# Edge arrays laid out by lane, and a sort that swaps weights and data, in a four-layer graph kernel

## The diff under test

The host hands the edge arrays over padded and transposed, so that edge 128t+p lies in lane p at column t, and `pay` is kept word by word (8 words of 784 columns) in SBUF. The copies read it there, in blocks of 36 tiles, one for each window; a later window overwrites what an earlier one wrote past its end. `by_dst` shrinks from 8 words to 4. The bf16 words for the sort are made in `route` and stay in SBUF. In the sort's permutation the rank one-hots become the weights, in two halves, and the words (5 x 26 columns, the 26th unused) the moving data; the turning back of the result goes.

```diff
+SC = 14
+LT = -(-E // (P * 2 * SC)) * 2 * SC
-        pay = sb("pay", [EP, EC, D_WORDS])
+        pay = sb("pay", [P, D_WORDS, LT + J])
+        of = lambda word: pay[:, word, 0:LT]
...
-                c.step(eng.memset(pay[:, :, :], 0.0))
-                c.step(eng.tensor_copy(pay[:, :, D_SRC], raw["src"][:, :]))
-                c.step(eng.tensor_copy(pay[:, :, D_LOC], raw["dst"][:, :]))
...
+            @block.scalar
+            def _(eng):
+                eng.wait_ge(s_ids, 48)
+                eng.activation(of(D_LOC), raw["dst"][:, :], ACT.Copy).then_inc(s_cast, 1)
+                eng.activation(of(D_SRC), raw["src"][:, :], ACT.Copy).then_inc(s_cast, 1)
...
-            def copy_tiles(eng, first, last):
-                eng.wait_ge(s_raw, 16)
-                regs = [eng.alloc_register(f"tile_{k.uid()}") for _ in range(COPIES)]
-                with eng.Fori(first // COPIES, last // COPIES) as i:
-                    eng.load(regs, tile_of[0:1, bass.ds(i * COPIES, COPIES)])
-                    for j, r in enumerate(regs):
-                        tile = eng.snap(r, min_val=0, max_val=LT)
...
-                eng.dma_start(by_tile[:, :, :], listed.rearrange("(t p) c -> p t c", p=P)).then_inc(s_raw, 16)
+            def copy_tiles(eng):
+                regs = [eng.alloc_register(f"tile_{k.uid()}") for _ in range(2)]
+                c = Count(eng, s_copy)
+                for w in range(NW):
+                    eng.load(regs[0:1], k.first_tile[0:1, w:w + 1])
+                    eng.load(regs[1:2], base_tile[0:1, w:w + 1])
+                    first = eng.snap(regs[0], min_val=0, max_val=LT)
+                    to = eng.snap(regs[1], min_val=0, max_val=NT)
+                    c.step(eng.tensor_copy(k.by_dst[:, bass.ds(to, J), 0:D_T16 + 1].rearrange("p t c -> p c t"),
+                                           pay[:, 0:D_T16 + 1, bass.ds(first, J)]))
...
+                eng.activation(k.words[:, 2, 0:LT, :], of(D_W).unsqueeze(2).to_broadcast([P, LT, 2]), ACT.Copy).then_inc(s_left, 1)
+                (words 0 and 1, the bins and word 3 alike on ScalarE; the remainder and word 4 on DVE)
                 norm_scalar(eng)
-                copy_tiles(eng, DVE_TILES, DVE_TILES + ACT_TILES)
...
-                c.step(eng.tensor_scalar(inside[:, :], loc, 0.0, None, ALU.is_ge))
-                (and three more operations that zero the weights of edges outside the window)
...  sort_bins
-            eng.dma_start(by_tile[:, :, :], k.listed.rearrange("(t p) c -> p t c", p=P)).then_inc(s_raw, 16)
-                eng.tensor_tensor(word[:, w % 2, :, :, :], hot[:, w % 3, :, :].unsqueeze(1).to_broadcast([P, WORDS, NW, J]),
-                                  words[:, :, bass.ds(first, J)].unsqueeze(2).to_broadcast([P, WORDS, NW, J]),
-                                  ALU.mult).then_inc(s_word, 1)
+                c.step(eng.tensor_tensor(in_pairs(hot_j[:, w % 2, :, :]), every(window_j, J),
+                                         own_bin[:, :, :].unsqueeze(2).to_broadcast([P, J, (NW + 1) // 2, 2]), ALU.is_equal))
+                for a in range(WORDS):
+                    eng.tensor_tensor(in_pairs(word[:, w % 2, :, a, :]), in_pairs(hot_j[:, w % 2, :, :]),
+                                      words[:, a, bass.ds(first, J), :].unsqueeze(2).to_broadcast([P, J, (NW + 1) // 2, 2]),
+                                      ALU.mult).then_inc(s_word, 1)
...
-                        last = eng.matmul(k.ps[0:M, PERM + w % 2, 0:SLOT],
-                                          word[:, w % 2, :, :, j].rearrange("p a s -> p (a s)"),
-                                          place[:, n % 3, i, :], start=j == 0, stop=j == J - 1)
+                        for half in range(2):
+                            last = eng.matmul(k.ps[:, PERM + half * 2 + w % 2, 0:M], place[:, n % 3, i, half * P:(half + 1) * P],
+                                              word[:, w % 2, j, :, :].rearrange("p a s -> p (a s)"), start=j == 0, stop=j == J - 1)
-                if w >= 1:
-                    turn_out(w - 1)
```

More of the change, by code:

```diff
@@ L27 @@
 NQUADS = -(-((E + NW * (P - 1)) // P) // QUAD)
-NTP = NT + QUAD * NQ0
+J = 36
+NTP = NT + J
 T4, T16 = 4, 16
@@ L152, in route @@
     k.first_tile, k.fit = k.sb("first_tile", [1, NW], I32), k.sb("fit", [P, 1])
-    routed = nc.dram_tensor("routed", [P * NT, D_WORDS], F32, kind="Internal").ap()
+    routed = nc.dram_tensor("routed", [P * (NT + LT), D_ROW], F32, kind="Internal").ap()
+    k.fits = k.sb("fits", [1, 1], I32)
+    k.edges = ExitStack()
+    k.words = k.sb("edge_words", [P, WORDS, LT + J, 2], BF16, k.edges)
+    k.bins = k.sb("edge_bin", [P, LT + J], F16, k.edges)
     own = ExitStack()
@@ L156, in route @@
         sb = lambda name, shape, dt=F32: k.sb(name, shape, dt, own)
-        pay = sb("pay", [EP, EC, D_WORDS])
[L158 to L163, removed]
+        pay = sb("pay", [P, D_WORDS, LT + J])
+        of = lambda word: pay[:, word, 0:LT]
+        win_i = sb("win_i", [P, LT], I32)
+        win = sb("win", [P, LT])
+        eq, cum, part = sb("eq", [P, LT]), sb("cum", [P, LT]), sb("part", [P, LT])
+        unit = sb("unit", [P, LT])
+        place = sb("place", [P, LT])
+        dest = sb("dest", [P, LT], I32)
+        left_over = sb("left_over", [P, LT])
         total = sb("total", [P, P])
@@ L181, in route @@
-        stage_w = sb("stage_w", [EP, 2, SC, D_WORDS])
-        early = own.enter_context(ExitStack())
[L183 to L189, removed]
@@ L190, in route @@
-        kind, bit, part_i = raw["rel"], win_i, dest
+        spans, twice = sb("spans", [P, NW]), sb("twice", [P, NW])
+        base_tile = sb("base_tile", [1, NW], I32)
+        listed = k.listed = nc.dram_tensor("listed", [P, D_WORDS, LT], F32, kind="Internal").ap()
+        early = own.enter_context(ExitStack())
+        raw = {s: k.sb(f"raw_{s}", [P, LT], I32, early) for s in ("src", "dst", "next", "rel")}
+        attr = k.sb("attr", [P, T4, LT], F32, early)
+        top = k.sb("top", [P, 2, LT], F32, early)
@@ L191, in route @@
+        differs = k.sb("differs", [P, 3, LT], F32, early)
+        kind, bit, part_i, after = raw["rel"], win_i, dest, raw["next"]
         ps = k.ps
         PREF, CNT, END, WIN = 0, 1, 3, 4
[L193 to L198, removed]
+        NCH = LT // (2 * SC)
@@ L199, in route @@
+        names = ("s_ids", "s_attr", "s_next", "s_w", "s_pad", "s_dve", "s_tot", "s_sums", "s_col", "s_end", "s_past", "s_win",
+                 "s_pay", "s_store", "s_cast")
+        (s_ids, s_attr, s_next, s_w, s_pad, s_dve, s_tot, s_sums, s_col, s_end, s_past, s_win,
+         s_pay, s_store, s_cast) = (k.sem(x) for x in names)
+        s_dest, s_staged, s_go, s_left, s_third = (k.sem(x) for x in ("s_dest", "s_staged", "s_go", "s_left", "s_third"))
         s_sc = [k.sem(f"s_sc_{h}") for h in range(2)]
@@ L288, in count_on_pe @@
             eng.wait_ge(s_past, 1)
[L289 to L292, removed]
+            for h in range(2):
+                last = eng.matmul(ps[:, WIN + h, 0:NT // 2], k.head[:, :], past[:, h * NT // 2:(h + 1) * NT // 2],
+                                  start=True, stop=True)
             last.then_inc(s_win, 1)
@@ L312, in places @@
             c.step(eng.tensor_copy(cum[:, :], dest[:, :]))
-            c.step(eng.scalar_tensor_tensor(dest[:, :], cum[:, :], float(NT), eq[:, :], ALU.mult, ALU.add))
+            c.step(eng.scalar_tensor_tensor(place[:, :], cum[:, :], float(NT), eq[:, :], ALU.mult, ALU.add))
+            c.step(eng.tensor_scalar(part[:, :], k.lane[:, 0:1].to_broadcast([P, LT]), float(LT), float(P * NT), ALU.mult, ALU.add))
+            c.step(eng.tensor_tensor(part[:, :], part[:, :], k.tile_no[:, 0:LT], ALU.add))
+            c.step(eng.tensor_tensor(part[:, :], part[:, :], place[:, :], ALU.subtract))
+            c.step(eng.scalar_tensor_tensor(part[:, :], win[:, :], 0.0, part[:, :], ALU.is_lt, ALU.mult))
+            c.step(eng.tensor_tensor(dest[:, :], part[:, :], place[:, :], ALU.add))
         with nc.Block() as block:
@@ L317, in _ @@
             def _(eng):
[L318 to L323, removed]
@@ L331, in _ @@
-                eng.dma_start(listed[E:(LT + 1) * P, :].rearrange("(p r) c -> p r c", r=2), tail[:, :, :]).then_inc(s_store, 16)
+                for name in ("dst", "src", "rel"):
+                    eng.dma_start(raw[name][:, :], a["edge_" + name]).then_inc(s_ids, 16)
+                eng.dma_start(attr[:, :, :], a["edge_attr"]).then_inc(s_attr, 16)
+                eng.dma_start(raw["next"][:, :], a["edge_next"]).then_inc(s_next, 16)
+                eng.dma_start(of(D_W), a["edge_w"]).then_inc(s_w, 16)
@@ L332, in _ @@
+                eng.dma_start(k.x[:, :, :], a["x"]).then_inc(s_store, 16)
+                eng.wait_ge(s_pad, 2)
+                eng.dma_start(routed[0:P * NT, :].rearrange("(p t) c -> p t c", p=P), k.by_dst[:, 0:NT, :]).then_inc(s_store, 16)
+                eng.wait_ge(s_w, 16)
+                eng.wait_ge(s_cast, 2)
```

(102 more changed lines are left out.)

151 lines of the change are left out of this document (42 added, 109 removed).

## The computation

```python
edge_index = jnp.stack([src, dst])            # dst is sorted
h = relu(layernorm(x)); x = x + L0(h, edge_index, ...)      # 2 steps: MLP and attention on [h[src], h[dst]], segment_sum by dst
h = relu(layernorm(x)); x = x + L1(h, edge_weight, src, dst, ...)   # weighted means along the edges, both ways
h = relu(layernorm(x)); x = x + L2(h, edge_index, edge_attr_4, ...) # kind = argmax(edge_attr_4); 4 steps of segment_sum and a GRU
h = relu(layernorm(x)); x = x + L3(h, edge_index, edge_type_16, ...) # segment_sum of (x W_rel)[src], over the degree
```

## The kernel as it stood

| what | value |
|---|---|
| time, median of 3 runs | 7622.57 us (7605.26 to 7633.46) |
| profiled execution: its time, its span | 7616.45 us, 7614.8 us |
| busy: PE, VectorE (DVE), ScalarE, GpSimd | 75%, 47%, 24%, 32% |
| `route`, first block (loads, words, counts), ends with L383 | 141.0 us from the start |
| in it on DVE: zeroing `pay` (L353); three 800-element copies into `pay` (L354, L355, L357); the T4 word (L368); three compares (L364) | 5.39 us; 0.88 to 0.89 each; 1.59; 4.79 together |
| in it on DVE: each store of a word at a stride (L217, L220, L223); the same arithmetic on contiguous words (L375) | 1.60 us; 0.99 |
| in it on DVE: 25 window totals (L206) | 26.1 us busy |
| `route`, masking of weights (L496, L497, L498, L500) | 0.9, 0.9, 1.0, 1.6 us |
| `sort_bins`, 25 windows: DVE busy for one-hots of rank (L656), ranks (L648, L649), scan (L634) | 127.4, 27.2, 43.4, 50.8 us |
| `sort_bins`: PE permutation (L701), 900 products | 204.7 us busy |

### Its profile

The page is one execution under the profiler, slowest core; times in us unless marked ns, Lnnn a source line. Parts: engine busy times, 40 slices in busy tenths (PEclk is TensorE's granted clock), DMA queues, the critical chain, the costliest instruction groups (busy, mean ns, idle before and its releaser), DMA issues. The chain is left out here.

```text
span 7614.8 us, 102580 instructions
## 1 busy us (share of the span) xinstructions
PE 5712.5 (75%) x30594; PEld 3961.8 (52%) x30595; DVE 3590.7 (47%) x7465; ACT 1838.8 (24%) x4636; POOL 2428.4 (32%) x2727
## 2 busy tenths in 40 slices
PE   0055677767777787777769889899898995877776
PEld 0044444436676666666754444444344442567766
DVE  5377999976666646666656511211211114211111
ACT  0300366644444434444430100100101001100000
POOL 0200000007777737777730000000000000477775
PEclk8566899999999989999989999999999997755555
DMA  6600366654444434444438355355453550411111
GB/s 76 21 0 0 126 205 205 208 171 129 126 130 128 129 83 124 128 122 128 129 70 320 112 198 191 125 191 172 143 192 112 205 191 27 164 52 53 52 53 49
DMA packets 468992, 959.40 MB, mean 126 GB/s; under 512 B 112101, under 2 KB 324559, under 8 KB 458688
## 3 DMA queue, kind: packets, MB, share of 16 engines
q1 hardware_dynamic: 364602, 689.54, 29.0%
q0 software_dynamic: 104192, 267.02, 12.8%
HBM read 748.05 MB, written 208.26 MB: 126 GB/s over the span
## 5 line engine op out<-in xcount | busy, mean ns | idle before, releaser
L1532 POOL DMA_INDIRECT ring<-rows,stage x1632 | 1600.2, 981 | 1460.3 <-ACT stage L1578 963.8
L1422 POOL DMA_INDIRECT ring<-rows,stage x808 | 765.0, 947 | 2901.8 <-ACT stage L1406 2655.8
L1199 PE MATMUL ps<-strip,trans_part 128*128 128x512 f16 (+1 forms) x8400 | 1646.0, 358 | 14.2 <-DVE trans_part L1162 14.2
L1603 PE MATMUL ps<-here,spread 128*128 x3264 | 939.2, 411 | 519.6 <-DVE spread L1543 265.3
L1199 PEld LDWEIGHTS ps<-strip,trans_part 128*128 128x128 bf16 x8400 | 780.3, 98 | 931.3 <-issue 66.0
L1603 PEld LDWEIGHTS ps<-here,spread 128*128 128x128 f32 x3264 | 565.7, 193 | 630.6 <-issue 585.8
L1562 DVE TENSOR_TENSOR ring<-ring,ps 128x512 f32<-128x512 f32 x816 | 561.1, 688 | 679.4 <-PE ps L1603 592.2
L1460 PE MATMUL ps<-ring,mark 128*128 128x128 f32 x1616 | 628.1, 492 | 290.7 <-DMA ring<-rows,stage 290.7
L1621 PE MATMUL ps<-ring,mark 128*128 128x128 f32 x3264 | 694.3, 301 | 0.0
L1158 DVE TENSOR_TENSOR trans<-ps,be 128x512 f32<-128x512 f32 x100 | 69.2, 692 | 1306.7 <-PE ps L1185 1306.7
L1621 PEld LDWEIGHTS ps<-ring,mark 128*128 128x128 f32 x3264 | 572.0, 196 | 44.0
(11 more groups left out here) (313 smaller groups left out, 6523.7 us busy)
## 6 DMA issues: line engine op xcount, KB each, us to landing
strip<-adj SPq DMA_DIRECT2D x400, 800.0 KB, 4.3
adj<-piece SPq DMA_DIRECT2D x125, 640.0 KB, 3.2
locs<-loc_rows SPq DMA_DIRECT2D x420, 128.0 KB, 3.2
ahead<-ahead_piece SPq DMA_DIRECT2D x125, 320.0 KB, 2.2
back<-back_piece SPq DMA_DIRECT2D x125, 320.0 KB, 2.5
sheet<-ahead SPq DMA_DIRECT2D x25, 1600.0 KB, 8.2
sheet<-back SPq DMA_DIRECT2D x25, 1600.0 KB, 7.6
ring<-rows,stage POOLq DMA_INDIRECT x2440
```

Source lines behind the costliest of these rows:

```text
L1199: last = eng.matmul(k.ps[:, b, 0:cols], part[:, s % TABLES, m, t * D:(t + 1) * D], strip[:, n % RING, c0:c0 + cols], start=n == 0 and m == ...
L1422: eng.indirect_dma_start(ring[:, t, :], None, rows, bass.IndirectOffsetOnAxis(stage[:, t:t + 1], 0)).then_inc(s_full[q], 16)
L1532: eng.indirect_dma_start(ring[:, t, :], None, rows, bass.IndirectOffsetOnAxis(stage[:, t:t + 1], 0)).then_inc(s_full[q], 16)
L1603: last = eng.matmul(hid[:, j, :], spread[:, q, t * P:(t + 1) * P], here[:, bass.ds(cols[t] * 2, W2)], start=True, stop=True)
```

## On the chip

New time over old: 0.9768, so faster.

The kernel after took 7436.87 us (median of 9 runs, 7380.94 to 7456.13) against 7606.71 us (10 runs, 7588.61 to 7633.46): a ratio of 0.9768, 95% interval 0.9743 to 0.9793, or 170 us less. The profiled execution after had a span of 7435.7 us, 179 us less than that of before. The table places these 179 us, by the same marks in both timelines; a stage runs from the mark above it.

A forecast was written before the change was run, and what follows sets the result against it. The first 850 us were taken as phases in a row, each bound by its slowest chain. Terms -25 - 97 - 4 - 64 - 13 = -203 us gave about 7420 us; predicted 7425 us, range 7375 to 7485.

The forecast's parts named there:

- The second block of routing: Edge preparation, from 143.34 us to the next phase at 300.5: about 60 us in place of 157, so -97 us.
- the mask: The weight mask in the edge preparation: its 4.4 us go, counted as -4 us.
- The head of the sort: Start of the sort: 59.6 us wait for the second read-back and 6 us of casts go, 2 us come back: -64 us.
- The sort's loop: Sort's 25 windows, VectorE longest: word product +27 us, wait for the permutation -40 us, net about -13 us.
- The first block: First block of routing, VectorE from 45.04 us: shorter chain, loads perhaps a few us earlier, about -25 us.
- The layers behind it keep their gathers and products: Layers after the first 850 us: gathers and products stay as they were, so the front's saving comes off the end.
- The rival: Sort: short paired products and doubled weight loads make PE the limit, 28 us a window for 18; 7680 us; slower: chance 0.02.

## Looking back

### Why the prediction was right, and where two of its terms were wrong

The kernel became faster because the preparation of the edge list, at the front of the program, where nothing overlaps it, became shorter by 240 us, from 844 to 603. The largest part is the two trips of the list through DRAM: with only these put back, the dense blocks began 102.5 us later and the kernel took 7550.8 us in place of 7436.87 (there each landed 66.5 us after its issue, 5.7 us more than in the kernel before). By the two traces the copies of tiles, 28 us in place of some 94, are the next part; shorter loads and arithmetic of the first block give 53.5 us and the sort's loop 17. Of these 240 us the attention passes of layer 0 gave 60 back: there GpSimd's gathers (one indirect DMA for the rows of 128 edges) met a VectorE operation with two SBUF inputs more often and went from 981 to 1022 ns in the mean. Making that operation as four short ones with one tensor input each took the kernel after to 7327.8 us and the kernel before to 7577.1, so that without the meeting the gap is 249 us and not 170.

The predicted 7425 us (7375 to 7485) lies 12 us from the measured 7436.87, but that is in part luck: two of the steps were off and partly cancelled. The front lost 240 us and not the 203 that were added up, and the passes behind it, which were to stay, took 60 us more. With the passes unchanged, an estimate from these marks is 7436.87 - 59.7 = 7377 us, at the lower edge of the range. The forecast also started from 7622.57 us, the median of three runs of the kernel before; that of ten was 7606.71.

- *The second block of routing, 97 us less, and the mask 4 us less: right.* The stage from 141.0 to 300.5 us became one from 87.5 to 146.2, 100.8 us less; the stage with the weight mask lost 3.9. The cost of a block copy, put at 1.2 us from two register loads, measured 1.15 us from one copy to the next.
- *The head of the sort, 64 us less, for the wait for the second read-back and the casts behind it: right,* 65.1.
- *The sort's loop, 13 us less: right in size and nearly in its parts.* The wait for the permutation fell by 52 us (40 were counted), the word product rose by 24 (27 were counted). Unforeseen were 12 us in the one-hots of the bin, 1096 ns in place of 628, read at a step of two elements since the change. The loop lost 17.2 us. That contiguous one-hots load faster agrees with the traces: 1800 weight loads of 127 ns took 154.6 us in place of 200.7 us for 900 of 316. But the permutation alone was not undone, so how much of the shorter wait is owed to the swap of weights and data is read from two traces and not from a run.
- *The first block, 25 us less, with loads that "may land a few us earlier": mis-sized.* Behind the landing of the attributes the block lost 24.8 us, though the terms that were named give about 14 of it: the stores and compares brought 3.7 us and not the 6 that were counted, the operations at the end, which had no number, 5.8, and some 5 are smaller pieces, most of it work that now runs ahead of the landing. The loads are the term that was mis-sized: the attributes landed at 16.3 us in place of 45.0, 28.7 us and not a few. With 125 lanes the DMA engines were three tenths busy at 130 GB/s, with 128 lanes nine tenths at some 400; cutting the same loads at lane 125 again moved the landing to 33.8 us.
- *"The layers behind it keep their gathers and products": wrong by 60 us.* The instructions are the same, but their meetings are not. In the passes of layer 0 a gather takes GpSimd 0.95 us with 0.30 us to the next, or 5.0 us for a quad of four tiles. For each quad VectorE makes the one-hot rows of the destinations in one operation of 0.67 us with two SBUF inputs. In 280 of the 408 quads of the kernel after, a gather starts within the first 0.2 us of that operation and takes 1.36 us in the mean; in the kernel before, in 91. The gathers that start outside it take 951 and 958 ns. The next rows then land late, VectorE waits for them (259 us in place of 87) and, in the stretch that was read, is at the same operation again when the same gather of the next quad starts, 5.4 us on. That the meeting costs the time is shown by replacing the operation: then 276 gathers start inside the short ones, at 952 ns in the mean, and the kernel after takes 7327.8 us. That the meeting sustains itself in this way is read from the timeline and was not tested apart. The Trainium skill, page "SBUF — State Buffer", section "Who interferes with whom", says that a VectorE instruction with two SBUF inputs contends with a GpSimd instruction that reads SBUF. The gathers, which the trace names with the SBUF tile `stage` as an input, agree where they start 0.13 us into such an operation, at 1.36 us; a gather that had run for 0.37 us when it began took its usual 0.95.
- *Open:* why the kernel after meets more often than before. Five profiled executions of kernels with the new front and the operation unaltered all had long passes (2252 to 2274 us); the one of before had 2200. Neither the stride of the records nor the addresses of the layers' tiles alone is the reason: with a stride of 32 bytes the passes took 2274 us, with the old addresses 2257; the two together were not run. Where the passes start against each other, and addresses in DRAM, were not tried.
- *The rival, that the sort would be limited by TensorE at 28 us a window: did not come.* A window took 426.6 / 25 = 17.1 us, and VectorE's wait for TensorE in the loop shrank from 84.9 to 33.0 us.

### What to carry to other kernels

Look for trips through DRAM that only turn a layout: two read-backs of the same list, put back, cost 102.5 us here, because they stood in a row with everything else. A lane count that spreads over all the DMA engines is worth more than it looks where a load opens the program: the step from 125 lanes to 128 was worth 17.5 us here. And when a change leaves a later stage's code alone, its time may still move, by 60 us here, if operations of two engines there are longer when they meet: compare the mean duration of each group before and after, not only the stage that was changed.

### What the runs showed of the hardware that was not expected

- A load over 125 lanes ran at 130 GB/s, over 128 lanes at some 400, as the slices of both traces show.
- A GpSimd gather that started 0.13 us into a VectorE operation of 0.67 us with two SBUF inputs took 1.36 us; one that had started 0.37 us ahead of it took 0.95, and the operation 0.68. Gathers that started inside an operation of 0.30 us with one tensor input took 952 ns in the mean. Over 1632 gathers the mean moved between 955 and 1031 ns, and the passes with it, from 2158 to 2274 us.
- Replacing one VectorE operation of 512 elements by four of 128 cost VectorE 95 us of busy time (371.7 for 276.9) and made the kernel 109 us faster.
- The same one-hot comparison of 900 16-bit elements took 628 ns with its broadcast operand at a step of one element and 1096 ns at a step of two.
